# A two-layer decoder on eight cores: the first queries from the raw sum, and reordered norms, gates and copies

## The chip, the cores and the metric

One Trainium2 chip. The same program runs on all 8 cores, each on 4 of the 32 sequences (256 tokens, in two tiles of 128 rows), with no traffic between cores. The metric is the device time of the slowest core in us, lower is better; the median of three runs is compared.

## The reference, cut to what matters

Two post-norm decoder layers over x (32, 64, 128), 16 heads of 8 features, with a context of the same shape. After each of six blocks the sum is normalised without learned weights. Here A to F name the blocks, and norm n (0 to 5) stands behind block n.

```python
def _layernorm(x, axis=-1, eps=1e-05):
    m = jnp.mean(x, axis=axis, keepdims=True)
    v = jnp.var(x, axis=axis, keepdims=True)
    return (x - m) / jnp.sqrt(v + eps)

x = _layernorm(x + _L0_attn_ref(x, ...))                # A: linear attention, elu + 1 features
x = _layernorm(x + _L0_xattn_ref(x, ctx, ctx, ...))     # B: causal attention over the context
x = _layernorm(x + _L0_ffn_ref(x, ...))                 # C: 2 shared experts, 4 routed (top 2)
x = _layernorm(x + _L1_attn_ref(x, ...))                # D: causal self-attention with rotation
x = _layernorm(x + _L1_xattn_ref(ctx, x, mask, ...))    # E: attention, position bias, key mask
x = _layernorm(x + _L1_ffn_ref(x, ...))                 # F: one gelu expert times its probability
```

In B the queries are `q @ Wq + bq` with q the normalised x. Since the normalisation is (y - mean(y)) / deviation per token, the same queries are y times a weight whose columns had their mean taken off, divided by the token's deviation.

## The kernel before, in words

The work of each engine is one list of instructions in an order written out by hand; semaphores tie the lists together. An engine does its list strictly in order, so a wait holds all that stands behind it. t is the tile (0 or 1), half is 8 of the 16 heads.

TensorE projects A's features (`lin_project`), makes its state and output (`lin_state`, `lin_out`), projects the context for B and E (`project_context`), turns the normalised rows (`turn_x`, L361), projects B's queries (`project`, L376) and makes the scores (`scores`, L419). `attention_body` (L480) is shared by B, D and E: exponentials (ScalarE, L745) are turned (L433), multiplied with the values (`attend`, L460), divided (VectorE), turned (L467) and projected (L471) into `y_sum`; `first_tile` starts the feed-forward on tile 0 before tile 1 is normalised. `keep_busy` (L304) puts idle products between stages. In C a block of 128 hidden features is one product for 256 tokens (L561) and two outputs (L577); `gate` (L530) makes the router's logits.

A norm has statistics on VectorE (`collect` L929, `variance` L933), 1/deviation, and the normalisation (`normalize`, L958). 1/deviation is made in one of two ways: on ScalarE as Exp(-0.5 Ln(v)) (L714, L719), for norms 1, 2, 3 and tile 1 of norm 5; or on GpSimd as a power (L1193), after VectorE has added epsilon (L937), for norms 0 and 4 and tile 0 of norm 5. GpSimd also masks keys (L1235, L1226), adds the bias table of E to the key mask (L1244) and makes the exponentials of F's router (L1210). B's keys, copied once per head under a mask, are made by ScalarE (three heads, L691) and VectorE (five, L965).

The lines of before that the change moves most, of VectorE and ScalarE:

```python
            def feed_forward_F():
                router_shift(1)
                for t in range(T):
                    router_weight(t)
...
                    collect(5, t, y_F[:, t, :])
                    variance(5, t)
                    normalize(5, t, y_F[:, t, :])
```
```python
            def attention_body(lay, following=None):
                exponentiate(lay, 0, 0)
                if lay is LAYER_E:
                    take_q(LAYER_E, 1)
                exponentiate(lay, 0, 1)
```

## Time and profile before

| | us |
|---|---|
| runs (3), median | 95.57 |
| lowest, highest | 95.54, 96.92 |
| profiled execution | 94.96 |
| its span on the slowest core (2) | 93.0 |
| spans of the eight cores | 92.0 to 93.0 |
| busy in the span: TensorE / VectorE / ScalarE / GpSimd | 80.1 / 51.6 / 48.2 / 22.6 |

The profiled execution's time is 1.96 above its span: what lies around the first and the last instruction. Times inside the span count from its start. A product in fp32 appears as two matmuls, a transpose as one. A row of the timeline that merges several instructions lasts from the first one's start to the last one's end.

### The profile page before, as it was taken

The page shows a single profiled execution, that of the slowest core. Times are in us where ns is not written, and L with a number is a line of the kernel's source. Part 1 is how long each engine was busy: PE and PEld are TensorE (multiplying, and loading weights), DVE is VectorE, ACT ScalarE, POOL GpSimd, SP SyncE. Part 2 cuts the span into 40 slices and gives each one's busy share as a digit, 9 for nine tenths or more (in the row PEclk, how much of TensorE's full clock was granted, in tenths as well). Part 3 has the DMA queues.
Part 4 walks back from the last instruction along what each step waited for, and adds up shares of the span by engine and source line. Part 5 has one row for each costly group of instructions (what it writes and reads, how often), then busy time and mean ns, then how long its engine had stood idle before and what let it go on. Part 6 is the DMA issues. An engine that isn't in the chain of part 4 may idle for free.

```text
span 93.0 us, 1862 instructions; the slowest of 8 cores (92.0 to 93.0 us)
## 1 busy us (share of the span) xinstructions
PE 80.1 (86%) x691; PEld 58.7 (63%) x691; DVE 51.6 (56%) x162; ACT 48.2 (52%) x126; POOL 22.6 (24%) x30
## 2 busy tenths in 40 slices
PE   6998997999998999999999999899893999998300
PEld 2694553368676899999999683288521578667200
DVE  0206897997721159420224485988659487445660
ACT  4024087297264575645541658688553498255620
POOL 7411065000007920000000047970000001066500
PEclk9999999999999999999999999999999999999955
DMA  2699999999960000000000000000000000000000
GB/s 58 134 242 292 253 276 309 328 315 275 171 163 0 0 0 4 0 0 0 7 0 0 0 0 0 0 7 0 0 0 0 0 7 0 0 0 0 0 28 28
DMA packets 3049, 6.73 MB, mean 72 GB/s; under 512 B 353, under 2 KB 1633, under 8 KB 3042
## 3 DMA queue, kind: packets, MB, share of 16 engines
q1 hardware_dynamic: 2754, 6.44, 25.7%
q10 hardware_dynamic: 288, 0.20, 0.7%
q8 instruction: 5, 0.08, 0.4%
q14 instruction: 2, 0.02, 0.1%
HBM read 6.50 MB, written 0.13 MB: 71 GB/s over the span
## 4 chain that ended last, share of the span: by engine, by line
PE 67%; DVE 16%; ACT 7%; issue 4%; POOL 2%; POOLq 1%; ACTq 0%
PE ps_s L561 9%; PE ps_s L577 6%; PE ps_m L460 6%; DVE row_max L994 5%; PE ps_s L419 5%; PE ps_s L304 5%; PE ps_m L577 4%; PE ps_t L577 3%; PE ps_t L433 3%; DVE shifted L1008 3%; ACT probs L745 3%; PE ps_s L552 3%; PE ps_m L471 2%; POOL g_exp L1210 2%; DVE heads L924 2%
## 5 line engine op out<-in xcount | busy, mean ns | idle before, releaser
L784 ACT ACTIVATE shifted<-ps_s,pc 128x256 f32<-128x256 f32 (+1 forms) x36 | 14.5, 426 | 11.5 <-PE ps_s L561 8.0
L561 PE MATMUL ps_s<-xT,w_ff 128*128 128x256 f32 x40 | 11.9, 380 | 0.0
L994 DVE TENSOR_REDUCE row_max<-ps_s 128x16 f32<-128x1024 f32 x6 | 7.3, 1220 | 3.3 <-PE ps_s L419 3.3
L1193 POOL TENSOR_TENSOR rstd<-var_eps,minus_half 128x1 f32<-128x1 f32 x5 | 3.0, 596 | 23.1 <-DVE var_eps L937 23.1
L577 PE MATMUL ps_s<-w_ff,shifted 128*128 128x128 f32 x48 | 8.1, 280 | 0.1
L577 PEld LDWEIGHTS ps_s<-w_ff,shifted 128*128 128x128 f32 x48 | 7.4, 191 | 1.1 <-ACT shifted L784 0.5
L1008 DVE TENSOR_TENSOR shifted<-ps_s,row_max 128x512 f32<-128x512 f32 x12 | 7.7, 685 | 0.2
L1244 POOL TENSOR_TENSOR rel_keys<-rel,key_neg 128x1024 f32<-128x1024 f32 x2 | 4.7, 2350 | 12.5 <-DMA rel<-in_rel_table 12.5
L1235 POOL TENSOR_TENSOR k_heads_D<-qkT,pa 128x512 f32<-128x512 f32 x2 | 2.1, 1049 | 22.2 <-DVE qkT L989 22.2
L745 ACT ACTIVATE probs<-shifted 128x512 f32<-128x512 f32 x9 | 5.6, 631 | 3.6 <-DVE shifted L1008 3.6
L419 PE MATMUL ps_s<-k_heads_B,qT 64*64 64x512 f32 x32 | 4.8, 610 | 2.1 <-ACT qT L731 1.5
L433 PE MATMUL ps_t<-pa,probs 128*128 128x128 f32 x36 | 5.7, 281 | 0.6 <-ACT probs L745 0.4
L561 PEld LDWEIGHTS ps_s<-xT,w_ff 128*128 128x128 f32 x40 | 6.1, 192 | 0.0
L433 PEld LDWEIGHTS ps_t<-pa,probs 128*128 128x128 f32 x36 | 4.0, 140 | 2.9 <-ACT probs L745 2.5
L552 PE MATMUL ps_s<-xT,w_ff 128*128 128x128 f32 x32 | 5.4, 291 | 0.4 <-issue 0.4
L304 PE MATMUL ps_s<-nothing 128*128 128x512 bf16 x12 | 4.8, 527 | 0.9 <-POOL nothing L1248 0.9
L714 ACT ACTIVATE log_var<-mean_var,eps 128x1 f32<-128x1 f32 x7 | 2.0, 293 | 6.2 <-DVE mean_var L933 3.8
L577 PEld LDWEIGHTS ps_m<-w_ff,shifted 128*128 128x128 f32 x32 | 4.8, 191 | 0.4
L577 PE MATMUL ps_m<-w_ff,shifted 128*128 128x128 f32 x32 | 4.9, 274 | 0.0
L552 PEld LDWEIGHTS ps_s<-xT,w_ff 128*128 128x128 f32 x32 | 4.2, 191 | 1.0 <-issue 0.6
L577 PE MATMUL ps_t<-w_ff,shifted 128*128 128x128 f32 x32 | 4.6, 283 | 0.1
L1104 DVE SCALAR_TENSOR_TENSOR y_C<-ps_m,g_weights,y_C 128x128 f32<-128x128 f32 x4 | 1.2, 348 | 5.9 <-PE ps_m L577 5.9
(185 smaller groups left out, 168.2 us busy)
## 6 DMA issues: line engine op xcount, KB each, us to landing
w_ff<-in_w_experts SPq DMA_DIRECT2D x7, 512.0 KB, 11.0
pc<-in_pack_c SPq DMA_DIRECT2D x1, 605.0 KB, 8.7
rel<-in_rel_table SPq DMA_DIRECT2D x2, 256.0 KB, 16.4
b<-in_b_rows SPq DMA_DIRECT2D x1, 448.0 KB, 16.3
pb<-in_pack_b SPq DMA_DIRECT2D x1, 289.5 KB, 5.0
pa<-in_pack_a SPq DMA_DIRECT2D x1, 204.5 KB, 3.4
pb<-in_pack_b SPq DMA_DIRECT2D x1, 128.5 KB, 3.5
xT<-in_xT SPq DMA_DIRECT2D x1, 128.0 KB, 2.6
```

The lines of the kernel that those rows point to most:

```text
L304: pe.matmul(bank_[:], nothing[:].broadcast_to([P, P]), nothing[:].broadcast_to([P, 512]), start=True, stop=True)
L419: mm = pe.matmul(ps_s[t][half][batch(b), :], q[rows_, batch(b)], k_heads[lay.name][rows_, t * BT + b, :, :], start=False, stop=True, skip_ ...
L433: mm = pe.transpose(ps_t[half][:, i * P:(i + 1) * P], probs[:, t, first:first + 2, :], ident)
L460: mm = pe.matmul(ps_m[t][batch(b), i * 2 * HV:(i + 1) * 2 * HV], probsT[:, t, i, batch(b)], v_heads[lay.name][:, t * BT + b, i, :], start= ...
L552: pe.matmul(h_bank[j % 3][:, tok(t)], w1(expert(f, 0), j), xT[:, 1 + 3 * f, tok(t)], start=True, stop=True).then_inc(s_mm1, 1)
L561: pe.matmul(h_bank[j % 3][:, 0:N], w1(e, j % FB), xT[:, 1 + 3 * f, :], start=True, stop=True)\
L577: pe.matmul(acc_bank[group][t][:, t * D:(t + 1) * D], h[:, (f * C_BLOCKS + j) % RING, tok(t)], w2(e, j % FB), start=first and (t == 0 or g ...
L745: act.activation(probs[:, t, some, :], shifted[:, t, some, :], ACT.Exp, scale=HD**-0.5 if lay is not LAYER_E else 1.0).then_inc(s_exp, 1)
L784: act.activation(h[:, k % RING, some], h_bank[j % 3][:, some], ACT.Relu if f == 0 else ACT.Gelu, bias=W("C_b1" if f == 0 else "F_b1")[:, j ...
L994: dve.tensor_reduce(row_max[:, t, :], ps_s_tile[t][:].rearrange("p (h k) -> p h k", k=S), AX.X, ALU.max)\
L1008: dve.tensor_tensor(shifted[:, t, some, :], ps_s[t][half][:].rearrange("p (h k) -> p h k", k=S), row_max[:, t, some].unsqueeze(2).broadcas ...
L1244: pool.tensor_tensor(rel_keys[:, t, :, :], rel[:], key_neg[:, t, :].unsqueeze(1).broadcast_to([P, H, S]), ALU.add)\
```

## The change

First attention (B): the sums y, not the normalised rows, are turned (`turn_y`) and multiplied with a weight that TensorE centres once (`centre_query_weight`, by the identity plus a matrix of -1/128); VectorE scales the rows by 1/deviation (`scale_rows`), and TensorE turns them back (`turn_rows`). The normalised rows are turned after the scores of tile 0, for the residual. B's context keys are projected before `lin_out`, its values after; E's context goes to another bank, after B's scores of tile 0. B's key masks are split over GpSimd (two heads), ScalarE (four) and VectorE (two).

Norms: those of tile 0 and 1 of norm 0 go to ScalarE; tile 1 of norms 1 and 2 go to GpSimd. Norm 2's statistics start per tile.

Orders: C's first gate stands inside `first_tile`, and tile 1's rows are turned ahead of tile 0's last output. D's rotated products are issued by tile and kind, its scores of tile 0 ahead of its values. E's queries of tile 1 are copied at the end of D's body. F's bias opens the sum on TensorE (`open_last`) in place of a step of VectorE and of two idle products; the router's first shift goes behind tile 1's statistics, and both normalisations of norm 5 behind both statistics.

```diff
-BY_LOG = (1, 2, 3)
-LAST = (5, 1)
+BY_LOG = ((0, 0), (0, 1), (1, 0), (2, 0), (3, 0), (3, 1), (5, 1))
+BY_POWER = ((1, 1), (2, 1), (4, 0), (4, 1), (5, 0))
...
-KEYS_B_ACT, KEYS_B_DVE = range(0, 3), range(3, 8)
+KEYS_B_POOL, KEYS_B_ACT, KEYS_B_DVE = range(0, 2), range(2, 6), range(6, 8)
...
+        context_bank = {"B": ps_s[1][0], "E": ps_t[1]}
...
+            def centre_query_weight():
+                pe.wait_ge(s_pb, 16)
+                pe.wait_ge(s_minus_mean, 1)
...
+                pe.matmul(ps_s[0][0][:, 0:P], ident, W("B_wq"), start=True, stop=False)
+                pe.matmul(ps_s[0][0][:, 0:P], minus_mean[:], W("B_wq"), start=False, stop=True)\
+                    .then_inc(s_centred_mm, 1)
...
+            def turn_y(t):
+                pe.wait_ge(s_y_A, t + 1)
+                pe.transpose(ps_t[0][:, tok(t)], y_A[:, t, :], ident).then_inc(s_yT_mm, 1)
+            def project_rows(t):
+                pe.wait_ge(s_yT, t + 1)
+                pe.wait_ge(s_centred, 1)
+                pe.matmul(ps_m[t][:, 0:P], yT[:, t, :], wq_centred[:], start=True, stop=True).then_inc(s_q_mm, 1)
+            def turn_rows(t):
+                pe.wait_ge(s_q_rows, t + 1)
+                pe.transpose(ps_m[t][:, P:2 * P], q_rows[:, t, :], ident).then_inc(s_proj, 1)
             def turn_x(n, t):
                 pe.wait_ge(s_x, normed(n, t))
+                if n == 0:
+                    pe.wait_ge(s_q, t + 1)
                 pe.transpose(turned_x(n, t), x_new[:, n, t, :], ident).then_inc(s_xT_mm, 1)
...
-                    keep_busy(ps_t[0], 2)
+                    keep_busy(ps_t[0], 2 if lay is LAYER_B else 1)
+                if lay is LAYER_E:
+                    open_last(0)
...
-                        keep_busy(ps_s[1][1], 1)
-                    turn_x(n, 1)
-                    if lay is LAYER_E:
                         gate(1, 1)
...
+            def open_last(t):
+                pe.wait_ge(s_b2_in, 16)
+                pe.matmul(acc_bank[NE][t][:, t * D:(t + 1) * D], ones, b2[:, NS + NE, :], start=True, stop=False,
+                          skip_group_check=True)
...
+                if f == 0:
+                    gate(0, 0)
                 output(f, 0, 0)
                 hidden_half(f, 3, 0)
                 for j in range(1, HALF_BLOCKS):
+                    if j == HALF_BLOCKS - 1:
+                        if f == 1:
+                            open_last(1)
+                        turn_x(1 + 3 * f, 1)
                     output(f, j, 0)
...
-                    for t in range(T):
-                        gate(0, t)
+                    gate(0, 1)
...
-            keep_busy(ps_s[1][1], 3)
+            project_context_keys("B")
+            keep_busy(ps_s[1][1], 1)
             for t in range(T):
                 lin_out(t)
-            project_context(0, "B")
-            project_context(1, "E")
+            centre_query_weight()
+            project_context_values("B")
+            turn_y(0)
             pe.wait_ge(s_const, 1)
+            pe.wait_ge(s_centred, 1)
             masks(LAYER_B, 0)
-            keep_busy(ps_t[0], 1)
-            turn_x(0, 0)
-            project(LAYER_B, 0)
-            turn_x(0, 1)
+            project_rows(0)
+            turn_y(1)
+            turn_rows(0)
+            project_rows(1)
             scores(LAYER_B, 0, 0)
             scores(LAYER_B, 0, 1)
-            project(LAYER_B, 1)
+            project_context_keys("E")
+            turn_rows(1)
+            project_context_values("E")
+            for t in range(T):
+                turn_x(0, t)
...
-            for t in range(T):
-                open_rotated(t)
+            open_rotated(0, 0)
+            open_rotated(0, 1)
+            open_rotated(1, 0)
             turn_x(2, 0)
-            keep_busy(ps_s[0][0], 1)
+            open_rotated(1, 1)
+            project_rotated(0, 0)
             turn_x(2, 1)
-            for t in range(T):
-                project_rotated(t)
+            project_rotated(0, 1)
+            project_rotated(1, 0)
+            project_rotated(1, 1)
             masks(LAYER_D, 0)
+            for half in range(HALVES):
+                scores(LAYER_D, 0, half)
             for t in range(T):
                 project_values(t)
-            for t in range(T):
-                if t:
-                    pe.wait_ge(s_rope_mul, 2 * T)
-                    masks(LAYER_D, t)
-                for half in range(HALVES):
-                    scores(LAYER_D, t, half)
+            pe.wait_ge(s_rope_mul, 2 * T)
+            masks(LAYER_D, 1)
+            for half in range(HALVES):
+                scores(LAYER_D, 1, half)
...
+            def mask_keys_B(some):
                 act.wait_ge(s_pa, 16)
                 act.wait_ge(s_kT, 1)
-                for i in KEYS_B_ACT:
+                for i in some:
                     last = act.activation(k_heads["B"][:, :, i, :], kT["B"][:].rearrange("p (b s) -> p b s", b=BC),
                                           ACT.Copy, scale=A("half_mask")[:, i:i + 1])
-                last.then_inc(s_kh["B"], 1)
+                if i == KEYS_B_ACT[-1]:
+                    last.then_inc(s_kh["B"], 1)
...
+            def take_centred():
+                act.wait_ge(s_centred_mm, 1)
+                act.copy(wq_centred[:], ps_s[0][0][:, 0:P]).then_inc(s_centred, 1)
+            def take_yT(t):
+                act.wait_ge(s_yT_mm, t + 1)
+                act.copy(yT[:, t, :], ps_t[0][:, tok(t)]).then_inc(s_yT, 1)
...
             def take_context_E():
-                act.wait_ge(s_context_mm, 2)
+                act.wait_ge(s_keys_mm, 2)
+                act.wait_ge(s_values_mm, 2)
+                act.copy(kT["E"][:], context_bank["E"][:, N:2 * N]).then_inc(s_kT, 1)
                 act.wait_ge(s_zeros, 2)
-                take_values("E", ps_s[1][1], 0, BC, s_vE)
...
                     activate(lay is LAYER_E, 3, t=0)
                 take_xT(lay.norm + 1, 1)
+                if following:
+                    take_q(following, 1)
...
+            take_context_B()
+            mask_keys_B(KEYS_B_ACT[0:3])
+            take_centred()
+            take_yT(0)
+            deviation(0, 0)
+            mask_keys_B(KEYS_B_ACT[3:])
+            take_yT(1)
+            deviation(0, 1)
+            take_q(LAYER_B, 0)
+            take_q(LAYER_B, 1)
             take_xT(0, 0)
-            take_q(LAYER_B, 0)
+            take_context_E()
             take_xT(0, 1)
-            take_context_E()
-            take_q(LAYER_B, 1)
             attention_body(LAYER_B)
             feed_forward(0)
-            for t in range(T):
...
+            def scale_rows(t):
+                dve.wait_ge(s_q_mm, t + 1)
+                dve.wait_ge(s_rstd_log, BY_LOG.index((0, t)) + 1)
+                dve.tensor_scalar(q_rows[:, t, :], ps_m[t][:, 0:P], rstd[:, t, :], None, ALU.mult).then_inc(s_q_rows, 1)
...
-                    router_shift(0)
                 dve.wait_ge(s_y, lay.tile(1))
                 collect(n, 1, y_sum[1])
                 variance(n, 1)
+                if lay is LAYER_E:
+                    router_shift(0)
...
+                            dve.wait_ge(s_sum_C[t], SUMS)
+                            collect(2, t, y_C[:, t, :])
+                            if t == 0:
+                                variance(2, 0)
+                normalize(2, 0, y_C[:, 0, :])
+                variance(2, 1)
+                normalize(2, 1, y_C[:, 1, :])
...
-                    dve.wait_ge(s_sum_F[t], 1)
+                    dve.wait_ge(s_gate, GATE_STEPS + 2 * T + 3 * (t + 1))
                     dve.wait_ge(s_mm2[t], C_BLOCKS + F_BLOCKS)
                     dve.scalar_tensor_tensor(y_F[:, t, :], acc_bank[NE][t][:, t * D:(t + 1) * D],
-                                             g_probs[:, t, NR - 1:NR], y_F[:, t, :], ALU.mult, ALU.add)\
-                        .then_inc(s_sum_F[t], 1)
-                    dve.wait_ge(s_sum_F[t], 2)
+                                             g_probs[:, t, NR - 1:NR], x_new[:, 4, t, :], ALU.mult, ALU.add)\
+                        .then_inc(s_sum_F, 1)
+                    dve.wait_ge(s_sum_F, t + 1)
                     collect(5, t, y_F[:, t, :])
                     variance(5, t)
+                for t in range(T):
                     normalize(5, t, y_F[:, t, :])
...
             dve.wait_ge(s_y_A, 1)
             collect(0, 0, y_A[:, 0, :])
+            variance(0, 0)
+            lin_divide(1)
             lin_residual(1)
-            variance(0, 0)
+            scale_rows(0)
             dve.wait_ge(s_y_A, 2)
             collect(0, 1, y_A[:, 1, :])
             variance(0, 1)
-            mask_keys_B(KEYS_B_DVE[0:1])
-            normalize(0, 0, y_A[:, 0, :])
-            mask_keys_B(KEYS_B_DVE[1:2])
-            normalize(0, 1, y_A[:, 1, :])
-            mask_keys_B(KEYS_B_DVE[2:])
+            mask_keys_B(KEYS_B_DVE)
+            scale_rows(1)
+            for t in range(T):
+                normalize(0, t, y_A[:, t, :])
             take_values_B()
...
                 pool.wait_ge(s_pa, 16)
                 pool.tensor_copy(id16[:], ident)
+                pool.wait_ge(s_kT, 1)
+                mask_keys("B", slice(KEYS_B_POOL.start, KEYS_B_POOL.stop))
                 pool.wait_ge(s_pb, 16)
                 pool.tensor_copy(causal[:], W("causal")).then_inc(s_const, 1)
-                for t in range(T):
-                    deviation(0, t)
                 pool.wait_ge(s_mask_in, 16 * BT)
...
+            pool.memset(minus_mean[:], -1.0 / D).then_inc(s_minus_mean, 1)
             pool.wait_ge(s_minus_half, 1)
             for n in "BED":
                 pool.memset(v_heads[n][:], 0.0).then_inc(s_zeros, 1)
             make_constants()
             add_output_bias(LAYER_B)
+            deviation(1, 1)
             add_key_mask()
+            deviation(2, 1)
             for t in range(T):
                 mask_turned_keys(t)
```

## Rows read from the trace of the kernel before

**Rows 1.** The profile's page, section 4: chain that ended last, by engine.
```profile
PE 67%; DVE 16%; ACT 7%; issue 4%; POOL 2%; POOLq 1%; ACTq 0%
```
**Rows 2.** Windows: stretch, length, busy us by engine, granted clock, DMA share, GB/s.
```profile
15.00:28.00 13.00, 12.26 (x127) 7.93 (x128) 9.19 (x20) 7.85 (x23) 0.60 (x1) 1.00 0.92 253
32.00:50.50 18.50, 18.50 (x131) 17.47 (x130) 7.11 (x31) 9.58 (x21) 1.07 (x1) 1.00 0.01 1
```
**Rows 3.** Timeline, VectorE at the start: start, length, engine, line, operation [idle before].
```profile
11.05 0.29 DVE L915 TENSOR_TENSOR y_A<-heads,x_in 128x128 f32<-128x128 f32 x1
...
11.86 0.17 DVE L933 BATCH_NORM_AGGREGATE mean_var<-stats 128x2 f32<-128x6 f32 x1
```
**Rows 4.** Timeline, ScalarE from the first queries to the first exponentials.
```profile
14.69 0.37 ACT L729 ACTIVATE qT<-ps_m,pb 128x128 f32<-128x128 f32 x1 [0.58 <-PE ps_m L376]
...
15.10 0.79 ACT L681 COPY v_heads_E<-ps_s 64x256 f32<-64x256 f32 x2
...
15.92 0.37 ACT L699 COPY kT_E<-ps_s 128x256 f32<-128x256 f32 x1
...
18.39 1.23 ACT L745 ACTIVATE probs<-shifted 128x512 f32<-128x512 f32 x2 [1.20 <-DVE shifted L1008]
```
**Rows 5.** Timeline, TensorE: the scores of tile 0 in the first attention.
```profile
15.17 1.20 PE L419 MATMUL ps_s<-k_heads_B,qT 64*64 64x512 f32 x8 [0.41 <-ACT qT L729]
```
**Rows 6.** Timeline, the end of the first attention: tile 1's norm, its first products.
```profile
27.83 0.30 ACT L714 ACTIVATE log_var<-mean_var,eps 128x1 f32<-128x1 f32 x1
...
28.40 0.41 DVE L958 TENSOR_SCALAR x_new<-ps_m,mean_var,rstd 128x128 f32<-128x128 f32 x1 [1.17 <-ACT rstd L719]
...
29.67 1.41 PE L552 MATMUL ps_s<-xT,w_ff 128*128 128x128 f32 x8 [0.40 <-issue]
```
**Rows 7.** Chain that ended last, in order of time: the last gate.
```profile
31.64 0.22 PE ps_m L538 x2
```
**Rows 8.** Timeline, the third attention: scores and maximum of tile 1.
```profile
72.19 1.19 PE L419 MATMUL ps_s<-k_heads_B,qT 64*64 64x512 f32 x8 [1.54 <-ACT qT L731]
...
73.42 1.23 DVE L994 TENSOR_REDUCE row_max<-ps_s 128x16 f32<-128x1024 f32 x1 [1.50 <-PE ps_s L419]
```
**Rows 9.** Timeline, the last layer: tile 1's statistics, the router, both last norms.
```profile
80.25 0.49 PE L471 MATMUL ps_m<-pc,headsT 128*128 128x128 f32 x2
...
81.35 0.29 DVE L929 BATCH_NORM_STATS2 stats<-ps_m 128x6 f32<-128x128 f32 x1
...
82.12 0.56 POOL L1193 TENSOR_TENSOR rstd<-var_eps,minus_half 128x1 f32<-128x1 f32 x1 [2.90 <-DVE var_eps L937]
...
85.07 1.65 POOL L1210 TENSOR_TENSOR g_exp<-base_e,g_shifted 128x8 f32<-128x8 f32 x1 [0.78 <-DVE g_sum L1082]
...
87.69 0.35 DVE L958 TENSOR_SCALAR x_new<-y_F,mean_var,rstd 128x128 f32<-128x128 f32 x1 [0.67 <-POOL rstd L1193]
...
88.59 0.35 DVE L1089 SCALAR_TENSOR_TENSOR y_F<-b,g_probs,x_new 128x128 f32<-128x128 f32 x1
...
90.53 0.34 DVE L958 TENSOR_SCALAR x_new<-y_F,mean_var,rstd 128x128 f32<-128x128 f32 x1 [0.66 <-ACT rstd L719]
```
**Rows 10.** Timeline, from the experts to the second attention's first scores.
```profile
50.74 0.47 DVE L943 BATCH_NORM_STATS2 stats<-y_C 128x6 f32<-128x128 f32 x2
...
51.95 0.77 DVE L958 TENSOR_SCALAR x_new<-y_C,mean_var,rstd 128x128 f32<-128x128 f32 x2 [0.52 <-ACT rstd L719]
...
52.35 0.33 PE L361 MATMUL ps_t<-pa,x_new 128*128 128x128 f32 x1
...
56.06 1.09 PE L419 MATMUL ps_s<-k_heads_D,qkT 64*64 64x512 f32 x8
```
**Rows 11.** The page, section 5: GpSimd's masks of keys, busy, mean ns | idle.
```profile
L1235 POOL TENSOR_TENSOR k_heads_D<-qkT,pa 128x512 f32<-128x512 f32 x2 | 2.1, 1049 | 22.2 <-DVE qkT L989 22.2
```
**Rows 12.** Timeline, TensorE's idle products at the start.
```profile
0.88 3.17 PE L304 MATMUL ps_s<-nothing 128*128 128x512 bf16 x7 [0.88 <-POOL nothing L1248]
...
8.72 0.82 PE L304 MATMUL ps_s<-nothing 128*128 128x512 bf16 x3
```

More of the change, by code:

```diff
@@ L217, in build @@
         s_sum_C = [sem(f"s_sum_C{t}") for t in range(T)]
-        s_sum_F = [sem(f"s_sum_F{t}") for t in range(T)]
+        s_sum_F = sem("s_sum_F")
         s_gate_mm, s_gate, s_gate_exp, s_b2_sum = names("gate_mm", "gate", "gate_exp", "b2_sum")
@@ L394, in project_values, with open_rotated @@
                 mm.then_inc(s_vD_mm, 1)
-            def open_rotated(t):
+            def open_rotated(t, i):
                 pe.wait_ge(s_rows, 16)
-                for i in range(2):
-                    for kind in range(2):
-                        pe.matmul(rotated[t][i][:, kind * P:(kind + 1) * P], R("D_b" + TURNED[i][kind]), ones,
-                                  start=kind == 0, stop=False, skip_group_check=True)
+                for kind in range(2):
+                    pe.matmul(rotated[t][i][:, kind * P:(kind + 1) * P], R("D_b" + TURNED[i][kind]), ones,
+                              start=kind == 0, stop=False, skip_group_check=True)
             def scores(lay, t, half):
@@ L430, in turn_probs @@
                     pe.wait_ge(s_vD, T)
+                elif lay is LAYER_B and half:
+                    pe.wait_ge(s_vE, 1)
                 for i in range(PAIRS):
@@ L1173, in _ @@
             feed_forward_C()
-            both_statistics(2, [y_C[:, t, :] for t in range(T)])
-            for t in range(T):
-                normalize(2, t, y_C[:, t, :])
             rope_products(0, 0)
```

117 lines of the change are left out of this document (53 added, 64 removed).

## The prediction

> **What bounds the kernel now.** I read the chain of waits first: TensorE holds 67% of it [rows 1], so the question is where TensorE works and where it only stands at the head of a queue. The windows answer that. In the expert stage, 32 to 50.5 us, it is busy in all 18.50 us [rows 2]: there only less work on TensorE, or an earlier start, helps. Elsewhere single waits decide, and in the timeline I looked at what ended the idle time ahead of each engine. Four places stand out. Before the first scores, the queries wait for a whole normalisation [rows 3 to 5]. After the first attention, TensorE waits 0.40 us for tile 1's transposed rows, and then does both gates [rows 6, 7]. In the third attention TensorE stood idle for 1.54 us until tile 1's queries were copied, and VectorE 1.50 us behind it [rows 8]. In the last layer VectorE finishes tile 0 before it goes on with tile 1 [rows 9].
>
> The sum is made against the profiled execution, 94.96 us: a span of 93.0 and 1.96 around it. The median of the runs, 95.57, is 0.6 above it.
>
> **Start, up to the first exponential.** Before, the scores of tile 0 started at 15.17 and its exponential at 18.39 [rows 4, 5]. Now the queries run beside the statistics. The sum y of tile 0 is there at 11.34 (11.05 + 0.29 [rows 3]). Its statistics no longer queue behind other work of VectorE: 0.29 [rows 9] and 0.17 [rows 3] with two hand-overs end at 11.9, against 12.03. ScalarE takes Ln and Exp, 0.57 from Ln's start to the normalisation [rows 6]: 1/deviation at 12.5. Beside it TensorE turns y (0.33 [rows 10]), ScalarE copies it (under the 0.37 of the copy with a bias [rows 4]; 0.3) and TensorE multiplies (0.49 as for a like product [rows 9]): 12.6. Scaling rows out of PSUM isn't in this trace. It costs at most the 0.41 of a normalisation out of PSUM, the same tile with one scalar more [rows 6], and at least the 0.29 of one pass over a tile [rows 3]; I take 0.4. Turned back (0.33), the queries are there at 13.4. Their copy to qT (0.37) is queued on ScalarE behind tile 1's Ln and Exp; these wait for tile 1's statistics, which now stand behind the scaling on VectorE and end near 13.35. So qT comes at 14.2 and the scores start at 14.3, **0.85 earlier**. The key masks are done by then: GpSimd's two heads are 512 columns, 1.05 in the like row [rows 11], from about 10.0, since the keys' product now stands ahead of the linear attention's output, where two idle matmuls go. The causal mask, queued behind them on GpSimd, comes at about 11.4, just before TensorE asks for it. The five new products and transposes per pair of tiles lie in TensorE's waits.
>
> But ScalarE has more to do between those scores and the exponential. Behind the scores (1.20 [rows 5]) TensorE has the second context's keys and then tile 1's turned rows, some 0.6 for both. ScalarE copies tile 1's qT from 16.15 to 16.5, waits for tile 0's transposed rows until 16.85, and takes these, the context's keys (0.37) and values (0.79) and tile 1's rows ahead of the exponential [rows 4]: it is free at 18.25, 3.95 after the scores' start, where the exponential came 3.22 after it. Of 0.85 there remains **0.1**. The maximum alone would come 0.65 earlier: the best end. If the scores started as before, the queue would cost 0.7: the worst.
>
> **First attention to experts.** Tile 1's deviation goes from ScalarE to GpSimd. Before, Ln started at 27.83 because three activations stood ahead of it, though VectorE began to wait at 27.23 (28.40 - 1.17) [rows 6]. GpSimd's way is a short addition on VectorE, 0.56 for the power [rows 9] and the hand-overs, for which I take 0.85: 28.1, 0.3 earlier, and the fourth activation is no longer behind Ln. TensorE turns the rows ahead of the last output of tile 0, not behind it, so tile 1's hidden products start near 29.3 instead of 29.67 [rows 6]. The first gate goes into TensorE's wait for the first activation (it overfills it by 0.2, counted in the 29.3); the chain has four such rows between the hidden products' end near 31.1 and 31.86, of which the last stands here with 0.22 [rows 6, 7]; two of them leave the path: 0.4. **0.75** in all, and it is kept, since TensorE has no idle time up to 50.5 [rows 2]. Ends: 0.4 (the gate alone) and 0.8. The power stands ahead of GpSimd's bias table, which waited for its transfer then anyway.
>
> **Experts to second attention.** Tile 0's statistics start once its sum is there (50.2), not behind tile 1's (50.74 [rows 10]). Its normalisation comes at 51.3 instead of 51.95, its rows are turned 0.65 earlier, and the first rotated product starts at 52.35. Tile 1 loses: its aggregation now waits on VectorE behind tile 0's normalisation, and the power takes longer than a free ScalarE: 52.6, about 0.2 late. The rotations stand in VectorE behind that normalisation; the last two products end near 54.75, and the first sum of queries near 55.45. TensorE does scores before values, so the scores start at 55.5 instead of 56.06 [rows 10]: **0.5**. Ends: 0.6, and -0.2 if tile 1's lateness decides.
>
> **Second to third attention.** Tile 1's copy to qT goes ahead of tile 0's exponential on ScalarE. Then TensorE need not idle 1.54 and VectorE 1.50 [rows 8]; less is gained, as VectorE is busy with tile 0's maximum and shifts almost until the new scores are done: near 72.05 instead of 73.42. ScalarE and TensorE follow by as much: **1.3**. Ends: 0.9 (should ScalarE's copies bind) and 1.4.
>
> **Last layer.** First, tile 1's statistics stood behind the router's first shift: 81.35, though its sum was ready 0.53 after the product's start at 80.25, at 80.8 [rows 9]. That gives 0.5, to the power, the rows and the second gate alike. The constant product of the bias (some 0.2 a tile, as the gate's rows [rows 7]) takes the place of idle matmuls. Second, the probability's power on GpSimd ends at 86.72 (85.07 + 1.65), but the last normalisation starts only at 90.53. Between them stood tile 0's power and normalisation (87.69) and, later, the bias step (88.59, 0.35 and a hand-over) [rows 9]. Now tile 1's weight comes straight after the power, and tile 0's power and normalisation lie beside it; VectorE pays 0.2 for the latter while ScalarE does Ln and Exp. The row of six short steps is then: power ends 86.2, weight 0.6, sum 0.4, statistics 0.55, Ln to normalisation 0.65: 88.45. **2.1** with the first 0.5. Ends: 1.2 (if tile 0's power holds up VectorE as before) and 2.2. Two results then leave 0.7 apart, not 2.8; they are small, and I count nothing.
>
> **Sum.** 0.1 + 0.75 + 0.5 + 1.3 + 2.1 = 4.75. From 94.96 that is 90.2, and from the median **90.8**.
>
> **Rivals.** *The queue eats the start*: it does not do what it says, the queries come no sooner than before, as tile 1's statistics hold ScalarE ahead of tile 0's copy, and the context's copies then delay the exponential: -0.7 instead of +0.1, **91.6**. For it speaks that ScalarE had only 1.20 us free there [rows 4], and 1.6 is put in; against it that y is there at 11.34.
>
> *Half the gains in the last two norms*: tile 1's lateness (-0.2 instead of 0.5) and tile 0's power (1.2 instead of 2.1): 95.57 - 3.15 = **92.4**. For it speaks GpSimd's strict order; against it that it idles between its powers [rows 9].
>
> *The start gains its full 0.65*: **90.3**, if ScalarE's copies overlap more than I count.
>
> *The clock falls, and the kernel is slower than before.* The first seven idle matmuls took 3.17, later three took 0.82 [rows 12]: per matmul 0.45 and 0.2 to 0.3, so TensorE began at 1.2 GHz and worked at 2.4 later. The granted clock was 1.00 in the stretches shown [rows 2]. The new start has more waits of TensorE, and fewer idle matmuls. If it fell back there and did not rise before the experts, the 12.26 us of TensorE's work between 15 and 28 [rows 2] would double, 67% of that on the chain: +8.2, **99.0**. It decides from a gap longer than the 1.54 us before the 72.19 row, behind which eight scores still took 1.19 as at 15.17 [rows 5, 8]; mine are under 1 us. The Trainium skill (TensorE: Matmul & The Clock Gate, What's actually happening) has the rule that idleness takes an array back to half its clock, and activity releases it. By that rule this case is real and would cost what is worked out here; the trace shows the release, and no fall behind any gap up to 1.54 us.
>
> **How the numbers follow.** Chances: forecast 0.55, queue 0.25, half the gains 0.08, full start 0.09, clock 0.03. The range leaves out the clock and the tails: from the full start with the other terms at their best ends (0.05, 0.1, 0.1 and 0.1 more), 89.9, to half the gains, 92.4. About 2% is what a measurement of this kernel tells from no change: faster means under 93.7, slower over 97.5. All cases but the clock lie below 93.7; some of the worst ends together would reach the middle: 0.94, 0.04, 0.02.
>
> **What would show it.** First scores near 14.3 and the first exponential near 18.3; ScalarE busy with the second context's values right before it. Tile 1's first hidden product 0.4 earlier against tile 0's, and one gate behind it. Scores of the second attention 0.5 earlier against the experts' end. No idle TensorE ahead of the third attention's second scores. In the last layer both normalisations close together, the last 2.3 after the probability's power. The prediction is wrong if ScalarE's queue or the maximum's own wait sets a later first exponential, or if the end still waits for tile 0's power.

## The result, and the profile after

The changed kernel took 91.42 us (median of 4 executions, 91.18 to 91.61) against 96.06 for the kernel before (4 executions, 95.54 to 96.92): ratio 0.952, 95% interval 0.942 to 0.962, so 4.8% faster. On another chip it was 91.14 against 95.32, ratio 0.956 (0.951 to 0.960). A ratio compares undisturbed executions of both kernels and a median all of them, so the two can differ a little. The profiled execution took 91.18 against 94.96; its span is 88.7 on core 2 (before 93.0), and 2.48 us lie around it (before 1.96).

TensorE now holds more of the chain than the 67% of [rows 1]. The page, section 4, chain that ended last by engine:

```profile
PE 78%; DVE 11%; ACT 4%; issue 3%; POOL 2%; ACTq 0%; POOLq 0%
```

The start, to compare with [rows 3 to 5]. ScalarE in the timeline of the changed kernel (start, length, engine, line, operation [idle before]):

```profile
14.05 0.20 ACT L789 ACTIVATE rstd<-log_var 128x1 f32<-128x1 f32 x1
14.16 0.35 ACT L798 ACTIVATE qT<-ps_m,pb 128x128 f32<-128x128 f32 x1
16.53 0.37 ACT L798 ACTIVATE qT<-ps_m,pb 128x128 f32<-128x128 f32 x1 [2.02 <-PE ps_m L396]
17.40 0.27 ACT L793 COPY xT<-ps_m 128x128 f32<-128x128 f32 x1 [0.51 <-PE ps_m L402]
17.57 0.38 ACT L770 COPY kT_E<-ps_t 128x256 f32<-128x256 f32 x1
17.83 0.79 ACT L741 COPY v_heads_E<-ps_t 64x256 f32<-64x256 f32 x2
18.65 0.27 ACT L793 COPY xT<-ps_m 128x128 f32<-128x128 f32 x1
18.81 1.15 ACT L814 ACTIVATE probs<-shifted 128x512 f32<-128x512 f32 x2
```

TensorE in the same stretch:

```profile
14.57 1.19 PE L458 MATMUL ps_s<-k_heads_B,qT 64*64 64x512 f32 x8 [0.73 <-ACT qT L798]
...
16.42 0.69 PE L369 MATMUL ps_t<-pb,ctxT 128*64 128x64 f32 x16
17.04 0.44 PE L402 MATMUL ps_m<-pa,x_new 128*128 128x128 f32 x2
```

The scores of tile 0 start at 14.57, 0.60 before those of [rows 5], but the exponential comes at 18.81, 0.42 behind that of [rows 4]. It has no idle time ahead of it: ScalarE is still at other copies. VectorE had the first half of the shifted scores ready near 18.0 (an estimate: half of the row that starts at 17.28):

```profile
12.87 0.35 DVE L1034 TENSOR_SCALAR q_rows<-ps_m,rstd 128x128 f32<-128x128 f32 x1 [0.38 <-PE ps_m L391]
...
13.45 0.18 DVE L1007 BATCH_NORM_AGGREGATE mean_var<-stats 128x2 f32<-128x6 f32 x1
...
16.02 1.23 DVE L1060 TENSOR_REDUCE row_max<-ps_s 128x16 f32<-128x1024 f32 x1
17.28 1.29 DVE L1074 TENSOR_TENSOR shifted<-ps_s,row_max 128x512 f32<-128x512 f32 x2
19.02 1.23 DVE L1060 TENSOR_REDUCE row_max<-ps_s 128x16 f32<-128x1024 f32 x1 [0.45 <-PE ps_s L458]
```

The end of the first attention, to compare with [rows 6]: tile 1's power on GpSimd starts 0.27 after the end of the aggregation (27.46 + 0.18), its normalisation waits 0.70 instead of 1.17, and TensorE goes into tile 1's products without idle time. Timeline of three engines:

```profile
27.46 0.18 DVE L1007 BATCH_NORM_AGGREGATE mean_var<-stats 128x2 f32<-128x6 f32 x1
...
27.91 0.58 POOL L1262 TENSOR_TENSOR rstd<-var_eps,minus_half 128x1 f32<-128x1 f32 x1 [8.31 <-DVE var_eps L1011]
28.53 0.41 DVE L1018 TENSOR_SCALAR x_new<-ps_m,mean_var,rstd 128x128 f32<-128x128 f32 x1 [0.70 <-POOL rstd L1262]
...
29.73 1.41 PE L594 MATMUL ps_s<-xT,w_ff 128*128 128x128 f32 x8
```

From the experts to the second attention, to compare with [rows 10]: the normalisation of tile 0 starts at 50.96 (before 51.95), its scores at 55.22 (before 56.06). Of these 0.84, 0.39 come from the stages ahead: the experts' first product of 256 tokens starts at 31.64 (before 32.03). Timeline of VectorE and TensorE:

```profile
50.96 0.35 DVE L1018 TENSOR_SCALAR x_new<-y_C,mean_var,rstd 128x128 f32<-128x128 f32 x1
...
52.26 0.35 DVE L1018 TENSOR_SCALAR x_new<-y_C,mean_var,rstd 128x128 f32<-128x128 f32 x1 [0.67 <-POOL rstd L1262]
```
```profile
55.22 1.19 PE L458 MATMUL ps_s<-k_heads_D,qkT 64*64 64x512 f32 x8 [0.28 <-DVE qkT L1055]
```

The third attention, to compare with [rows 8]: neither TensorE nor VectorE waits ahead of tile 1's scores and maximum. Timeline of VectorE:

```profile
68.57 1.22 DVE L1060 TENSOR_REDUCE row_max<-ps_s 128x16 f32<-128x1024 f32 x1 [0.19 <-PE ps_s L458]
69.83 1.29 DVE L1074 TENSOR_TENSOR shifted<-ps_s,row_max 128x512 f32<-128x512 f32 x2
71.22 1.23 DVE L1060 TENSOR_REDUCE row_max<-ps_s 128x16 f32<-128x1024 f32 x1
```

The last layer, to compare with [rows 9]: the probability's power on GpSimd ends at 84.16 and the last normalisation starts 2.23 later (before 3.81). Timeline of GpSimd and VectorE:

```profile
82.51 1.65 POOL L1279 TENSOR_TENSOR g_exp<-base_e,g_shifted 128x8 f32<-128x8 f32 x1 [0.85 <-DVE g_sum L1148]
84.15 0.56 POOL L1262 TENSOR_TENSOR rstd<-var_eps,minus_half 128x1 f32<-128x1 f32 x1
```
```profile
84.19 0.16 DVE L1148 TENSOR_REDUCE g_sum<-g_exp 128x1 f32<-128x8 f32 x1
...
85.65 0.32 DVE L1018 TENSOR_SCALAR x_new<-y_F,mean_var,rstd 128x128 f32<-128x128 f32 x1
86.39 0.34 DVE L1018 TENSOR_SCALAR x_new<-y_F,mean_var,rstd 128x128 f32<-128x128 f32 x1 [0.42 <-ACT rstd L789]
```

**A table by stages.** The span is cut at rows that every kernel has, and the table gives the distance from each to the next. From s2 on these distances agree on the eight cores of an execution within 0.04 us, but for two events that are told below; s1 agrees within 0.1 on most cores and is up to 0.6 longer on single ones. So they show hundredths where the times scatter by tenths. s1: first sum y_A to first exponential; s2: to the statistics of tile 1 behind the first attention; s3: to the experts' first product of 256 tokens; s4: through the experts to the first maximum of the second attention; s5: to that of the third; s6: to its maximum of tile 1; s7: to tile 1's statistics behind it; s8: to the router's maximum of tile 1; s9: to the last normalisation.

| kernel | s1 | s2 | s3 | s4 | s5 | s6 | s7 | s8 | s9 | sum |
|---|---|---|---|---|---|---|---|---|---|---|
| before | 7.34 | 8.32 | 5.32 | 25.22 | 12.13 | 4.04 | 7.93 | 3.22 | 5.96 | 79.48 |
| changed | 7.76 | 8.31 | 4.52 | 24.80 | 12.13 | 2.65 | 7.49 | 3.29 | 4.39 | 75.34 |
| gain | -0.42 | 0.01 | 0.80 | 0.42 | 0 | 1.39 | 0.44 | -0.07 | 1.57 | 4.14 |

y_A itself starts at 11.05 in both traces. From the last normalisation to the end it is 2.47 before and 2.31 now, which makes 4.3 of span.

### The profile page after: what moved, and what is told of

Its sections match the earlier page's. It is cut to its first block, busy times and chain, and to the rows that moved or that the text cites. A ratio compares the mean times of both kernels' runs of the same rounds, so it can differ in the third digit from the quotient of the medians.

```text
span 88.7 us, 1881 instructions; the slowest of 8 cores (87.7 to 88.7 us)
## 1 busy us (share of the span) xinstructions
PE 79.0 (89%) x692; PEld 59.7 (67%) x697; DVE 51.6 (58%) x159; ACT 49.4 (56%) x130; POOL 23.5 (26%) x32
## 4 chain that ended last, share of the span: by engine, by line
PE 78%; DVE 11%; ACT 4%; issue 3%; POOL 2%; ACTq 0%; POOLq 0%
PE ps_s L603 10%; PE ps_m L503 7%; PE ps_s L619 6%; PE ps_s L458 6%; PE ps_s L310 4%; PE ps_t L474 4%; PE ps_m L619 4%; PE ps_s L594 3%; PE ps_t L619 3%; PE ps_m L514 3%; POOL g_exp L1279 2%; DVE heads L998 2%; PE ps_m L310 2%; PE ps_s L407 2%; DVE den_inv L996 2%
## 5 line engine op out<-in xcount | busy, mean ns | idle before, releaser
L310 PE MATMUL ps_s<-nothing 128*128 128x512 bf16 x10 | 4.3, 555 | 0.9 <-POOL nothing L1317 0.9
L619 PEld LDWEIGHTS ps_t<-w_ff,shifted 128*128 128x128 f32 x32 | 4.1, 191 | 0.3 <-ACT shifted L853 0.3
```

The source lines that it names most:

```text
L310: pe.matmul(bank_[:], nothing[:].broadcast_to([P, P]), nothing[:].broadcast_to([P, 512]), start=True, stop=True)
L619: pe.matmul(acc_bank[group][t][:, t * D:(t + 1) * D], h[:, (f * C_BLOCKS + j) % RING, tok(t)], w2(e, j % FB), start=first and t == 0 and g ...
```

## The experiments

All are made from the changed kernel and ran on three chips, each beside the kernel before; so across groups the ratios compare, not the times. "Sum" is the last column of the table above, for a core without one of the events below.

| kernel | median us | ratio to before, 95% | sum |
|---|---|---|---|
| as_changed | 91.14 | 0.956 (0.951 to 0.960) | 75.33 |
| old_start | 91.41 | 0.947 (0.940 to 0.955) | 74.92 |
| ctx_first | 90.27 | 0.946 (0.942 to 0.951) | 74.62 |
| best | 90.27 | 0.947 (0.942 to 0.951) | 74.62 |
| q_late | 93.88 | 0.982 (0.977 to 0.988) | 76.59 |
| norm_each | 91.85 | 0.961 (0.956 to 0.967) | 76.13 |
| shift_first | 91.29 | 0.956 (0.950 to 0.962) | 75.53 |
| log_one | 90.91 | 0.951 (0.944 to 0.957) | 75.62 |
| q_filled | 92.84 | 0.974 (0.967 to 0.980) | 76.60 |
| turn_early | 90.39 | 0.952 (0.945 to 0.959) | 74.27 |
| gate_late | 91.70 | 0.962 (0.953 to 0.970) | 75.78 |
| turn_log | 89.75 | 0.943 (0.938 to 0.948) | 74.58 |

### The start: as_changed, old_start, ctx_first

as_changed is the changed kernel once more. old_start takes back everything ahead of the first attention's body: the queries from the normalised rows, the old order of the contexts, of the key masks, and of the deviations of norm 0.

> The changed kernel again, beside the others on the same chip. Span 88.7, some 91.4 us, 0.952 of the kernel before. First exponential of the first attention at 18.8 (before: 18.39).

> The changed kernel with the whole start of the kernel before: queries from the normalised rows, powers of norm 0 on GpSimd, masks three and five, both contexts ahead of the scores. All else stays changed. Theory (the new start costs: ScalarE takes the second context between the scores and the first exponential): the exponential comes at 18.4 again, and the rest follows, so 0.4 faster than the changed kernel, span 88.3. Rival (the new start pays, in tile 1 or later): slower than the changed kernel by 0.1 to 0.6, span 88.8 to 89.3.

ctx_first keeps the new start and moves the second context ahead of the first scores on TensorE, and between the two copies of queries on ScalarE:

```diff
             project_rows(1)
+            project_context_keys("E")
+            project_context_values("E")
             scores(LAYER_B, 0, 0)
             scores(LAYER_B, 0, 1)
-            project_context_keys("E")
             turn_rows(1)
-            project_context_values("E")
...
             take_q(LAYER_B, 0)
+            take_context_E()
             take_q(LAYER_B, 1)
             take_xT(0, 0)
-            take_context_E()
```

> The changed kernel with the second context's keys and values ahead of the first scores on TensorE, and its copies on ScalarE between the two copies of the queries, where ScalarE was idle for 2.02 us. Theory (ScalarE's queue alone holds the exponential): scores start 0.2 to 0.3 later, at 14.8, and the exponential comes at 18.05 instead of 18.81; span 0.7 shorter, 88.0. Rival 1 (VectorE binds: its copies of the values and the maximum hold the shift): the exponential not before 18.6, span 88.5 or more. Rival 2 (the delayed scores bind): exponential at 19 or later, span 89 or more.

With the old start s1 is 7.35, with the new one 7.75: the new start loses 0.4 us. With ctx_first it is 6.95 on the core shown. ScalarE now waits for VectorE ahead of the exponential, as it should:

```profile
14.85 0.37 ACT L770 COPY kT_E<-ps_t 128x256 f32<-128x256 f32 x1 [0.47 <-PE ps_t L369]
15.12 0.79 ACT L741 COPY v_heads_E<-ps_t 64x256 f32<-64x256 f32 x2
...
17.87 1.23 ACT L814 ACTIVATE probs<-shifted 128x512 f32<-128x512 f32 x2 [0.70 <-DVE shifted L1074]
```

So it was the place of the second context: its products and copies, put where ScalarE waited anyway, cost nothing. (TensorE's and ScalarE's part of the move were not tried apart.) 0.80 is gained in s1, 0.09 lost in s2, and the time fell by 0.9. The time of old_start is less clear. In its profiled execution TensorE of core 7 stood 1.15 us ahead of the first gate, behind a weight load that was done, with no releaser shown. This makes its s3 5.77 instead of 4.50 on that core. What it waited for is open. In four of its six executions the span of one core is 1.2 to 2.5 above that of the next, which lifts the median; the other two took 90.12 and 90.43. By the ratios old_start is some 0.8 us faster than as_changed (0.947 and 0.956, the intervals just overlap): 0.41 of this is the sum, and some 0.4 lies around the span, 1.9 to 2.1 us in all six executions against 2.4 in as_changed.

### The second attention: best

best is ctx_first, and VectorE adds up tile 0's rotated queries right after their product:

```diff
             rope_products(0, 1)
+            rope_sum(0, 1)
             rope_products(1, 0)
             rope_products(1, 1)
-            rope_sum(0, 1)
```

> As the one before, and in the second attention VectorE adds up tile 0's queries right after their product, ahead of tile 1's products. Theory (the scores of tile 0 wait for that sum): scores of the second attention 0.3 earlier against the experts' end, span 87.7. Rival (the masks of the keys on ScalarE and GpSimd are as late, or tile 1 then binds): 0.1 or less, span 87.9 to 88.1.

The first maximum came 0.24 earlier (s4 24.56) and all of it was lost before the third attention (s5 12.37 instead of 12.13), as the rival had it: tile 1 then binds. Tile 1's scores follow ahead of tile 0's turning on TensorE, and they waited for tile 1's masked keys. ScalarE's masks of these came last, at 56.46 (55.18 + 1.28), and GpSimd's start at 55.22, at 54.80 in ctx_first. Timelines of ScalarE and TensorE in best:

```profile
55.18 1.28 ACT L806 ACTIVATE k_heads_D<-qkT,pa 128x128 f32<-128x128 f32 x4 [1.19 <-DVE qkT L1055]
```
```profile
56.56 1.20 PE L458 MATMUL ps_s<-k_heads_D,qkT 64*64 64x512 f32 x8
```

Both masks wait for tile 1's sums on VectorE (qkT). The timelines of VectorE and GpSimd in best show what made these late:

```profile
52.39 0.29 DVE L1055 TENSOR_TENSOR qkT<-rotating 128x128 f32<-128x128 f32 x1
52.60 0.42 DVE L1048 TENSOR_TENSOR rotating<-ps_s,pc 128x256 f32<-128x256 f32 x1
53.06 0.89 DVE L1055 TENSOR_TENSOR qkT<-rotating 128x128 f32<-128x128 f32 x1
```
```profile
52.76 1.05 POOL L1304 TENSOR_TENSOR k_heads_D<-qkT,pa 128x512 f32<-128x512 f32 x1 [1.41 <-DVE qkT L1055]
```

The sum that met GpSimd's mask took 0.89 instead of 0.29 and ended 0.14 behind the mask's end. The 0.60 that VectorE lost there is more than the 0.42 by which tile 1's keys came late; so the meeting may be the whole reason that nothing was gained, but no run moves the sum out of the mask's way.

### The third attention: q_late and q_filled

q_late takes back the place of one copy of ScalarE; q_filled also puts idle products into the gap.

```diff
                 exponentiate(lay, 0, 0)
+                if lay is LAYER_E:
+                    take_q(LAYER_E, 1)
                 exponentiate(lay, 0, 1)
...
-                if following:
-                    take_q(following, 1)
```
```diff
                     project(following, 1)
-                    keep_busy(ps_t[0], 1)
+                    keep_busy(ps_t[0], 7)
```

> The changed kernel, but the third attention's copy of tile 1's queries is issued behind tile 0's first exponential again, as before. Theory (the copy's place in ScalarE's order makes VectorE and TensorE wait): the maximum of tile 1 starts 4.0 us behind that of tile 0 instead of 2.65, TensorE idles 1.5 us ahead of tile 1's scores, and the time is 1.3 us above the changed kernel's 91.1: 92.4. Rival (VectorE's own work on tile 0 sets the pace there, the copy is worth half at most): 3.3 us between the two maxima, 91.7.

> As q_late (tile 1's queries copied behind tile 0's first exponential in the third attention), with six more idle products of TensorE in the gap ahead of tile 1's scores. q_late took 93.88, 2.7 above the changed kernel, where its wait is 1.4 long; on core 4 the scores behind the gap took 2.08 instead of 1.19 at a granted clock of 0.50, on the other seven cores 1.19 at 1.00. Theory (the rest is TensorE's clock, which falls behind the gap on one core or another): with the gap filled every core's scores take 1.2, the maxima stand 4.05 us apart as on q_late's other cores, and the time is 91.1 + 1.4 = 92.5. Rival (the rest is the wait's own doing, and the clock is chance): 93.9 again, with a core at 0.5 behind the filled stretch.

On seven cores of q_late s6 is 4.04 to 4.05, as before the change, and s7 7.36: together 1.26 more than in the changed kernel. But the ratio rose by 0.027, some 2.6 us. On core 4, the slowest, something else is added. Timeline of TensorE and windows of core 4 (stretch, length, busy by engine, granted clock, DMA share, GB/s):

```profile
67.00 1.19 PE L458 MATMUL ps_s<-k_heads_B,qT 64*64 64x512 f32 x8
...
71.05 2.08 PE L458 MATMUL ps_s<-k_heads_B,qT 64*64 64x512 f32 x8 [1.54 <-ACT qT L800]
```
```profile
66.00:70.00 4.00, 3.23 (x18) 1.26 (x18) 2.64 (x6) 1.63 (x6) 0.00 (x0) 1.00 0.00 0
70.00:71.00 1.00, 0.00 (x0) 0.00 (x0) 0.78 (x2) 0.79 (x3) 0.00 (x0) 0.98 0.00 0
71.00:73.00 2.00, 1.95 (x8) 0.40 (x8) 0.00 (x0) 0.53 (x1) 0.00 (x0) 0.50 0.03 8
73.00:74.00 1.00, 1.00 (x9) 0.87 (x6) 0.83 (x1) 0.00 (x0) 0.00 (x0) 0.50 0.00 0
```

Behind the 1.54 us of idleness the granted clock was 0.50, which is 1.2 GHz, where the other seven cores kept 1.00 (2.4 GHz) behind the same gap. It cost core 4 0.90 in s6 and 0.63 in s7. The Trainium skill (TensorE: Matmul & The Clock Gate, What's actually happening) has the array fall to half its clock in idleness; this trace agrees on core 4, while the same gap left the other seven at 1.00. With the gap filled all eight cores kept 1.00 through it and s6 stayed at 4.04, the slowest core was at 89.5 to 90.1 us in the five executions instead of 91.2 to 91.6, and the time fell to 92.84. That is 0.3 above the 92.5 that the theory gave; in three of the five executions 2.7 to 3.2 us lay around the span instead of 2.4, and nothing shows why.

### The last layer: norm_each, shift_first, turn_early

```diff
                     variance(5, t)
-                for t in range(T):
                     normalize(5, t, y_F[:, t, :])
```

> The changed kernel, but the last norm of tile 0 is written as soon as its own 1/deviation is there, ahead of tile 1's weighting, as before. Theory (VectorE waits for GpSimd's power of tile 0, which stands behind the exponential's power, and tile 1's whole row of short steps stands behind that wait): tile 1's router sum starts 0.85 us later against the end of the probability's power, the last normalisation 3.1 us behind that power's end instead of 2.2; 92.0 against 91.1. Rival (only the normalisation's own 0.35 us comes onto the path): 2.6 us, 91.5.

s9 is 5.18 instead of 4.38, on all cores: 0.80. VectorE stands still for tile 0's power, and tile 1's router sum (g_sum) is behind that. Timeline of VectorE in norm_each:

```profile
83.88 0.15 DVE L1011 TENSOR_SCALAR var_eps<-mean_var 128x1 f32<-128x1 f32 x1
84.71 0.35 DVE L1018 TENSOR_SCALAR x_new<-y_F,mean_var,rstd 128x128 f32<-128x128 f32 x1 [0.67 <-POOL rstd L1261]
84.97 0.15 DVE L1148 TENSOR_REDUCE g_sum<-g_exp 128x1 f32<-128x8 f32 x1
```

shift_first moves `router_shift(0)` back ahead of tile 1's statistics.

> The changed kernel, but VectorE takes the router's first maximum and shift ahead of tile 1's statistics again, as before. Theory of the forecast (the statistics' delay goes through the power, the rows and the second gate to the end): the statistics 0.5 us later, everything behind them too, 91.6 against 91.1. Rival (tile 1's rows are there at 80.2 but TensorE turns them only at 80.7, behind tile 0's outputs and the bias product, so that most of the delay is hidden): statistics 0.5 later, the second gate 0.1 later, 91.2.

The statistics come 0.57 later (s7 8.06), yet the router's second maximum only 0.21 later (s8 2.94 instead of 3.30): the rival. Tile 1's rows were waiting for TensorE: in the changed kernel they are normalised at 80.49 and turned at 80.95.

turn_early is ctx_first with tile 1's rows turned sooner in the last layer:

```diff
-                    if j == HALF_BLOCKS - 1:
-                        if f == 1:
-                            open_last(1)
+                    if j == HALF_BLOCKS - 1 - f:
                         turn_x(1 + 3 * f, 1)
...
                         gate(1, 1)
+                        open_last(1)
```

> As ctx_first (the second context projected and copied ahead of the first scores' copies), and in the last layer tile 1's rows are turned one output product earlier, with the bias product of tile 1 behind the second gate. Theory (tile 1's rows wait 0.45 us for TensorE behind tile 0's outputs and that product, and the row of steps to the end hangs on them): the second gate, the probability's power and the end come 0.3 earlier, 90.0 against 90.27. Rival (ScalarE's fourth activation of tile 0 stands ahead of the copy of the rows, or the router's first power holds GpSimd): at most 0.1, 90.2.

s8 fell from 3.30 to 2.95, as the theory had it. The time did not show it (90.39 against 90.27, on different chips, intervals overlapping): in the profiled execution y_A started at 11.39 on the slowest core, against 10.92 in that of ctx_first, which is more than the 0.35.

### The end of the first attention: log_one, gate_late, turn_log

log_one makes 1/deviation of tile 1 behind the first attention on ScalarE again:

```diff
-BY_LOG = ((0, 0), (0, 1), (1, 0), (2, 0), (3, 0), (3, 1), (5, 1))
-BY_POWER = ((1, 1), (2, 1), (4, 0), (4, 1), (5, 0))
+BY_LOG = ((0, 0), (0, 1), (1, 0), (1, 1), (2, 0), (3, 0), (3, 1), (5, 1))
+BY_POWER = ((2, 1), (4, 0), (4, 1), (5, 0))
```

> The changed kernel, but 1/deviation of tile 1 behind the first attention is made on ScalarE again (logarithm and exponential, behind the three activations) and not by GpSimd's power. Theory: the normalisation starts 0.4 us later against the statistics (1.8 instead of 1.4), tile 1's hidden products as much later, and the time is 0.3 to 0.4 above the changed kernel's 91.1: 91.5. Rival (TensorE is busy with tile 0's outputs until then): the normalisation later, the hidden products at most 0.1 later, 91.2.

gate_late moves C's first gate back behind tile 1's hidden products.

> The changed kernel, but the first gate of the experts stands behind tile 1's hidden products again, with the second, as before. Theory of the forecast (four rows of gates on the chain there, two of which had left it): the first shared block starts 0.4 us later against tile 1's hidden products, and the time is 0.4 above the changed kernel's 91.1 to 91.4: 91.6. Rival (in its new place the gate delays tile 0's fourth hidden block and so its activation by as much): tile 1's hidden products start 0.2 earlier, and the time is 0.2 above or the same.

s3 is 4.52 in the changed kernel, 4.80 with log_one and 4.96 with gate_late: the power is worth 0.28 there and the gate's place 0.44; 0.08 of the 0.80 is left for the earlier turning of the rows, which no run takes back alone. gate_late's time is 91.70, 0.962 of before against 0.956. Yet log_one's time did not rise with it (ratio 0.951 against 0.956 of shift_first beside it and of as_changed). Its span is as long as its sum says, but only 1.8 us lie around it, in all four executions, against 2.4 in the changed kernel. turn_log puts the same step on top of turn_early.

> As turn_early, with 1/deviation of tile 1 behind the first attention on ScalarE as in log_one. log_one's hidden products came 0.27 later against the statistics, and yet it took 90.91: its time was 1.8 above its span, that of the changed kernel 2.4. If what lies around the span goes with this step, it does so here too: span 0.2 longer than that of turn_early, time 0.3 shorter (89.7). If it was chance, the time is 0.2 longer (90.2).

Again s3 is 4.80, and again 1.8 lie around the span, in all five executions: 89.32 to 89.80, against 90.17 to 91.56 for turn_early beside it. With 0.943 it is the fastest kernel of this study, though its interval overlaps that of ctx_first. That the step changes what lies around the span is shown twice; but old_start, which leaves this step alone, had 1.9 to 2.1 there, so the step isn't the only one that does. By what means is open.

## Why the prediction came out as it did

Forecast 90.8, measured 91.42: within the range, 0.6 above the likeliest. Against the profiled execution, 94.96 - 4.75 = 90.2 was forecast and 91.18 measured, 0.97 more. 0.52 of this is the start, 0.52 is what lies around the span, and the other terms nearly cancel. They do so with the help of 0.16 that the forecast had left out: from the last normalisation to the end it is 0.16 shorter, where two results leave closer together and nothing was counted. Between the two medians, 96.06 and 91.42, lie 4.64, close to the forecast's 4.75; that is luck, as the kernel before was half a us slower in these four executions than in the three that the forecast started from.

**The start was mis-sized: +0.1 forecast, -0.42 measured.** The order of events was as written; two lengths were not. First, tile 1's statistics were put near 13.35. They ended at 13.63, since VectorE waited 0.38 for TensorE's product ahead of the scaling; the scaling itself, bounded by 0.29 and 0.41, took 0.35. So the copy of the queries ran from 14.16 to 14.51, and the scores started at 14.57, not at 14.3. Second, ScalarE's queue took 4.24 from the scores to the exponential, not 3.95. Tile 1's copy of queries started 1.96 behind the scores instead of 1.85, and tile 0's transposed rows came 0.87 behind that copy instead of 0.70 (forecast 16.15 and 16.85, measured 16.53 and 17.40): TensorE has the sixteen products of the second context's values (0.61 on the chain) and the turning in between. The rival "the queue eats the start" (-0.7, 91.6) was right about the effect, and the median is nearer to it than to the forecast, though partly by luck: the start lost 0.42 and not 0.7, and the rest lies around the span, of which the rival says nothing. It was wrong that the queries come no sooner, for they came 0.6 sooner. ctx_first shows that the place of the second context, in TensorE's list and ScalarE's, was the whole of the loss.

**First attention to experts: 0.75 forecast, 0.80 measured**, in the two parts that were named (power 0.28, gate 0.44).

**Experts to second attention: 0.5 forecast, 0.42 measured.** Tile 1's lateness did not decide. Even 0.24 more, in best, went nowhere: behind this point tile 1's keys set the pace there, late as VectorE's sums of them were.

**Second to third attention: 1.3 forecast, 1.39 between the maxima and 0.13 lost behind them (s7 is 7.36 in q_late and 7.49 here), 1.26 in all.** What the forecast did not price is the clock. The case that it named, a fall at the new start, did not come: behind the start no core of the changed kernel's profiled execution is under 1.00 before 86 us. But it took from the trace of before that no fall follows a gap of up to 1.54 us; q_late showed one behind just that gap, on one core of eight, and the slowest core is what counts. Where executions of before had a slowest core with a mean clock of 0.959 (93.4 and 93.5 us), this may be the reason, but it isn't shown: those executions have no trace here. A mean under 1 alone is no sign of it. In the traced execution of before core 2 has 0.977, and all that it lacks is the end, at 0.50 from 88.9 on, some 2 us behind TensorE's last product. The fall behind the gap took core 4 of q_late to 0.981; both together would make 0.958. In the changed kernel the gap is gone, and in its profiled execution no core's mean clock is under 0.992.

**Last layer: 2.1 forecast, 2.07 measured** (0.44 + 0.13 in s7, -0.07 in s8, 1.57 in s9). The end's part holds up: of 1.57, 0.80 is the order of the two normalisations. The other 0.77 is what two bias steps took on VectorE, 0.38 each from the start of one to the next step (one of them in [rows 9]). norm_each bears this out, as in this stage it differs from before by these steps: from the router's second maximum to tile 1's sum (g_sum) it takes 2.99 and before 3.38, from there to the last normalisation 2.19 and 2.58. In the first part the sum is right and the way there was not. The shift was said to give its 0.5 to the power, the rows and the second gate alike; taken back alone it costs 0.21. What remains, some 0.29, fits turning tile 1's rows ahead of tile 0's last output, which the forecast counted in C and not here; turn_early, which goes further that way, gained 0.35 more. That part of the cause was not undone alone.

**Around the span** nothing was foreseen, and 0.5 was lost there. Two edits with nothing in common give most of it back, each alone: the old start (1.9 to 2.1) and the power of log_one and turn_log (1.8). The cause stays open.

## What to carry to other kernels

A value made sooner on one engine is worth nothing if the next engine's list has other work ahead of its use: write out, row by row, what each of the two engines does between the old and the new moment, and move the work that nobody waits for into a wait that is there anyway. Two edits ahead of the same instruction need not add up, as one can hide the other's delay; undo each alone before either is given its price. With all cores counted by the slowest, distances between named rows of the trace resolve hundredths of a us where times need many executions for tenths.

## What the runs showed of the hardware

**The slowest core is mostly the one whose start is slow.** Behind y_A most cores take the same time within a tenth, but y_A starts at 9.57 on core 3 and at 10.80 on core 2 of the same execution of as_changed. TensorE's first products in the timelines of core 2 and of core 3 make the difference of 1.23:

```profile
3.84 1.06 PE L319 MATMUL ps_t<-row 128*128 128x128 f32 x4
4.69 1.06 PE L321 MATMUL ps_s<-row 128*128 128x128 f32 x4
5.55 0.98 PE L326 MATMUL ps_t<-pa,xT 128*128 128x128 f32 x4
6.36 0.61 PE L329 MATMUL ps_s<-pa,xT 128*128 128x128 f32 x4
```
```profile
3.79 0.61 PE L319 MATMUL ps_t<-row 128*128 128x128 f32 x4
4.24 0.61 PE L321 MATMUL ps_s<-row 128*128 128x128 f32 x4
4.68 0.61 PE L326 MATMUL ps_t<-pa,xT 128*128 128x128 f32 x4
```

Four products take 0.85 from group to group on core 2 and 0.45 on core 3, and core 2 comes to the short time only in the third group. The granted clock reads 1.00 in this stretch on both, so the profile's clock record doesn't show it; the durations do. The prediction's reading of the first idle products [rows 12] as half the clock rests on durations too: the record reads 1.00 there.

**GpSimd blocks an addition of VectorE.** The 0.29 that became 0.89 beside GpSimd's mask appeared on all eight cores of best (0.89 or 0.90). The operation reads two tiles in SBUF, as the mask does; the product ahead of it, which reads PSUM and lay beside the mask too, kept its 0.42. The Trainium skill (SBUF — State Buffer, SBUF: two separate sides) has a lock between the two engines for instructions of VectorE with two inputs in SBUF, held until the other's instruction ends; the end of the sum 0.14 behind that of the mask agrees.
